# P's quadrant exchange split between SP and GpSimd in an attention kernel, with two reorderings

**Profiler page.** How to read it: one execution, slowest core, us unless ns; L and a number is a source line. 1 busy time by engine, 2 the same in 40 slices (tenths; PEclk the granted TensorE clock), 3 DMA queues, 4 the chain that set the end, 5 groups by cost and what they waited for, 6 DMA issues and landing times.

```text
span 625.3 us, 8906 instructions
## 1 busy us (share of the span) xinstructions
PE 573.3 (92%) x2651; PEld 469.0 (75%) x2651; DVE 487.6 (78%) x964; ACT 270.9 (43%) x494; POOL 151.5 (24%) x294
## 2 busy tenths in 40 slices
PE   6999799999999999999369799899999999996867
PEld 4678688888888888888258588688878788785745
DVE  5899597979797896979288596878779595966687
ACT  6635434535343444446042532534344435432652
POOL 0013050503223050503206050321406060503200
PEclk9989899999999999999769999999999999998999
DMA  8945455464554554554642456355445455464550
GB/s 267 322 145 163 143 156 155 144 160 147 124 180 98 161 142 131 174 168 169 176 118 70 124 143 176 119 141 166 111 141 154 126 172 147 135 186 153 192 169 35
DMA packets 64486, 95.44 MB, mean 153 GB/s; under 512 B 12560, under 2 KB 28304, under 8 KB 64208
## 3 DMA queue, kind: packets, MB, share of 16 engines
q1 hardware_dynamic: 54448, 80.47, 42.5%
q0 software_dynamic: 10016, 14.70, 8.5%
HBM read 68.38 MB, written 2.62 MB: 114 GB/s over the span
## 4 chain that ended last, share of the span: by engine, by line
DVE 28%; SPq 24%; PE 19%; issue 14%; DMA 11%; ACT 4%; DVEq 0%; ACTq 0%
SPq L296 21%; DMA raw<-wo_u_dram 4%; DMA raw<-ctx_u_dram 4%; DVE tp L1071 4%; DVE soft L1067 3%; DVE w_lo L953 3%; SPq L267 3%; DVE pt_lo L959 2%; PE ps L442 2%; PE pa L442 2%; PE pa L443 2%; PE pa L444 2%; PE ps L443 2%; PE ps L444 2%; DVE wk_lo L953 2%
## 5 line engine op out<-in xcount | busy, mean ns | idle before, releaser
L396 POOL DMA_DIRECT2D vx<-vx x256 | 132.2, 525 | 200.6 <-DVE vx L1019 193.9
L442 PE MATMUL pk<-ctx_hi,wk_lo 128*128 128x512 f32 x256 | 101.4, 396 | 15.3 <-DVE ctx_lo L953 15.3
L443 PE MATMUL pa<-ctx_lo,wv_hi 128*128 128x512 f32 x256 | 101.4, 396 | 0.0
L442 PE MATMUL pa<-ctx_hi,wv_lo 128*128 128x512 f32 x256 | 101.3, 396 | 0.0
L444 PE MATMUL pa<-ctx_hi,wv_hi 128*128 128x512 f32 x256 | 101.2, 395 | 0.0
L443 PE MATMUL pk<-ctx_lo,wk_hi 128*128 128x512 f32 x256 | 101.1, 395 | 0.0
L444 PE MATMUL pk<-ctx_hi,wk_hi 128*128 128x512 f32 x256 | 101.0, 394 | 0.0
L959 DVE TENSOR_TENSOR pt_lo<-soft,pt_hi 128x512 fp32r<-128x512 f32 x60 | 38.8, 688 | 61.4 <-ACT pt_hi L766 61.0
L717 ACT CAST w_hi<-raw 128x512 fp32r<-128x512 f32 x128 | 74.5, 619 | 27.3 <-DMA raw<-wo_u_dram 15.1
L953 DVE TENSOR_TENSOR w_lo<-raw,w_hi 128x512 fp32r<-128x512 f32 x128 | 80.1, 682 | 0.7 <-ACT w_hi L717 0.5
L757 ACT ACTIVATE soft<-soft,st 128x1024 f32<-128x1024 f32 x32 | 37.0, 1155 | 78.0 <-DVE st L1058 78.0
(11 more groups left out here) (182 smaller groups left out, 1066.9 us busy)
## 6 DMA issues: line engine op xcount, KB each, us to landing
raw<-wkv_u_dram SPq DMA_DIRECT2D x64, 256.0 KB, 2.9
raw<-wq_u_dram SPq DMA_DIRECT2D x64, 256.0 KB, 4.0
raw<-wo_u_dram SPq DMA_DIRECT2D x64, 256.0 KB, 4.2
soft<-tp SPq DMA_DIRECT2D x240, 64.0 KB, 2.1
raw<-ctx_u_dram SPq DMA_DIRECT2D x32, 256.0 KB, 4.0
vx<-vx POOLq DMA_DIRECT2D x256, 32.0 KB, 2.0
raw<-tab_i_dram SPq DMA_DIRECT2D x4, 258.0 KB, 4.1
maskt<-mask_dram SPq DMA_DIRECT2D x4, 256.0 KB, 5.7
```

Source lines behind the costliest of these rows:

```text
L396: pool.dma_start(vf[quad(c), a * 2 * P:(a + 1) * 2 * P], vt[quad(a), c * 2 * P:(c + 1) * 2 * P]).then_inc(v_in, 16)
L442: nc.tensor.matmul(acc, st_lo, mv_hi, start=first, stop=False)
L443: nc.tensor.matmul(acc, st_hi, mv_lo, start=False, stop=False)
```

**Timings so far.**

| what | value |
|---|---|
| median of three executions | 624.27 us (623.51 to 626.32) |
| the profiled execution: its time, its span | 627.34 us, 625.3 us |
| busy: PE, DVE, ACT, POOL | 573.3, 487.6, 270.9, 151.5 us |
| P transfers (L296): 240 of 64.0 KB, issue to landing | 2.1 us |
| V transfers (L396): 256 of 32.0 KB, one issue on POOL | 525 ns |
| PE waits for pt_lo at 320.86 us | 4.61 us |
| granted TensorE clock, 300 to 334 us (batch change) | 0.75 |
| granted TensorE clock, 122 to 266 us (steps of batch 0) | 1.00 |
| granted TensorE clock, 547 to 583 us (step 14 and the start of 15) | 0.91 |

**Computes.**

```python
def xattn(query, key, value, mask, wq, wk, wv, wo):      # query 2x64x1024, key = value = context 2x1024x1024
    q = rope((query @ wq) as 2 x 32 heads x 64 x 128)
    k = rope((key @ wk) as 2 x 8 heads x 1024 x 128)     # each shared by 4 query heads
    v = (value @ wv) as 2 x 8 heads x 1024 x 128
    attn = softmax(q @ k.T / sqrt(128) + mask)
    return (attn @ v) as 2 x 64 x 4096 @ wo

x = x + xattn(layernorm(x), ctx_4096, ctx_4096, mask, wq, wk, wv, wo)
x = x + autocorrelation(layernorm(x))                    # rfft, irfft, top 6 lags
x = x + lora_experts(layernorm(x))                       # 4 experts, top 2, rank 16
```

**Modification.** SP sends 8 of the 16 transfers of P and GpSimd the other 8, after the V transfers that stand before them in GpSimd's order. Each transfer moves one run of 2 KB per partition where it moved two of 1 KB, so P's rows come in another order, and the copies of O put this right. At the batch change six of the second half's eight context units are requested before P, where it was four. In step 14 the copies of O stand before the last four weight units, and the early weight units before V's second transpose.

```diff
--- before.py
+++ after.py
@@ -203,7 +203,7 @@
         xt_ps, xt_h, xt_l, seeded = sem("xt_ps"), sem("xt_h"), sem("xt_l"), sem("seeded")
         kproj, k_mul, k_rot, k_h, k_l = sem("kproj"), sem("k_mul"), sem("k_rot"), sem("k_h"), sem("k_l")
         vproj, vtr, v_in, v_h, v_l = sem("vproj"), sem("vtr"), sem("v_in"), sem("v_h"), sem("v_l")
-        p_tr, p_in = sem("p_tr"), sem("p_in")
+        p_tr, p_in, p_in_pool = sem("p_tr"), sem("p_in"), sem("p_in_pool")
         q_saved, q_back, o_saved, o_back, o_used = (
             sem(n) for n in ("q_saved", "q_back", "o_saved", "o_back", "o_used"))
         qproj, q_mul, q_rot, qtr, q_h, q_l = (sem(n) for n in ("qproj", "q_mul", "q_rot", "qtr", "q_h", "q_l"))
@@ -238,6 +238,8 @@
         QUAD = P // 4
         moves = tuple(itertools.product(range(4), range(4)))
 
+        p_moves = moves[0::2], moves[1::2]
+
         def quad(n):
             return slice(n * QUAD, (n + 1) * QUAD)
 
@@ -250,6 +252,13 @@
 
         def pt_view(t, i):
             return blk(t, i % 2).rearrange("p (c x i) -> p x c i", c=2, x=8)
+
+        def weighed_half(t):
+
+            return ps[:, 0:G * SQ].rearrange("p (h c t i) -> p t h c i", h=2, c=2, t=2)[:, t]
+
+        def o_half(dst, t):
+            return dst.rearrange("p (t h b c i) -> p t b h c i", t=2, h=2, b=B, c=2)[:, t, 1]
 
         def v_part(b):
             return vf.rearrange("p (a m i) -> p m a i", a=4, m=8)[:, 4 * b:4 * b + 4]
@@ -292,10 +301,8 @@
             def exchange_p(s):
 
                 sp.wait_ge(p_tr, 2 * s + 2)
-                for a, c in moves:
-                    sp.dma_start(soft[quad(c), :].rearrange("p (t a f) -> p t a f", t=2, a=4)[:, :, a],
-                                 tp[quad(a), c * UW:(c + 1) * UW].rearrange("p (t f) -> p t f", t=2)
-                                 ).then_inc(p_in, 16)
+                for a, c in p_moves[0]:
+                    sp.dma_start(blk(soft[quad(c), :], a), blk(tp[quad(a), :], c)).then_inc(p_in, 16)
 
 
             for n, kind, j in PROLOGUE:
@@ -331,10 +338,10 @@
                 load_unit(step.ctx(i), ctx_u[1, i])
             step = Step(HKV - 1, HKV - 1)
             load_wv(step, 0)
-            for i in range(4):
+            for i in range(6):
                 load_unit(step.ctx(i), ctx_u[1, CH + i])
             exchange_p(HKV - 1)
-            for i in range(4, CH):
+            for i in range(6, CH):
                 load_unit(step.ctx(i), ctx_u[1, CH + i])
             load_wk(step, 1)
             sp.wait_ge(masked, 4 * HKV)
@@ -396,6 +403,12 @@
                     pool.dma_start(vf[quad(c), a * 2 * P:(a + 1) * 2 * P],
                                    vt[quad(a), c * 2 * P:(c + 1) * 2 * P]).then_inc(v_in, 16)
 
+            def exchange_p(s):
+
+                pool.wait_ge(p_tr, 2 * s + 2)
+                for a, c in p_moves[1]:
+                    pool.dma_start(blk(soft[quad(c), :], a), blk(tp[quad(a), :], c)).then_inc(p_in_pool, 16)
+
             def save_q(m):
                 pool.wait_ge(q_h, 2 * m + 2)
                 pool.dma_start(q_d[m], qst[:, :]).then_inc(q_saved, 16)
@@ -415,20 +428,24 @@
             save_q(0)
             exchange_v(0, again=False)
             for s in range(HKV - 1):
+                exchange_p(s)
                 save_q(s + 1)
                 save_o(s)
                 exchange_v(s + 1)
             pool.wait_ge(q_saved, 16 * HKV)
             restore_q(HKV)
+            exchange_p(HKV - 1)
             save_o(HKV - 1)
             exchange_v(HKV)
             pool.wait_ge(o_saved, 16 * HKV)
             pool.dma_start(ost[:, :], o_d[0]).then_inc(o_back, 16)
             restore_q(HKV + 1)
+            exchange_p(HKV)
             exchange_v(HKV + 1)
             for s in range(HKV + 1, STEPS - 1):
                 restore_o(s)
                 restore_q(s + 1)
+                exchange_p(s)
                 exchange_v(s + 1)
             restore_o(STEPS - 1)
             pool.wait_ge(vproj, KB * STEPS - 1)
@@ -760,7 +777,8 @@
             def pt_his(s, quarters, first=False):
                 for i in quarters:
                     if i == 0:
-                        act.wait_ge(p_in, 256 * s + 256)
+                        act.wait_ge(p_in, 128 * s + 128)
+                        act.wait_ge(p_in_pool, 128 * s + 128)
                     if i >= 2 or not first:
                         act.wait_ge(pv, 4 * s + i - 1)
                     nc.scalar.copy(pt_view(pt_hi, i), p_part(i)).then_inc(pt_h, 1)
@@ -776,7 +794,8 @@
                 act.wait_ge(pv, 4 * s + 4)
                 if not first:
                     act.wait_ge(o_saved, 16 * s)
-                nc.scalar.copy(ost[:, :], ps[:, 0:G * SQ]).then_inc(o_raw, 1)
+                nc.scalar.copy(ost.rearrange("p (t a i) -> p a t i", t=2, a=4),
+                               ps[:, 0:G * SQ].rearrange("p (a t i) -> p a t i", a=4, t=2)).then_inc(o_raw, 1)
 
             oh = o_hi.rearrange("p (h b t) -> p b h t", h=G, b=B)
 
@@ -789,6 +808,11 @@
                 nc.scalar.copy(oh[:, 0], ost.rearrange("p (h t) -> p h t", h=G)).then_inc(o_h, 1)
 
             def o_hi_1(s):
+                act.wait_ge(pv, 4 * s + 4)
+                nc.scalar.copy(o_half(o_hi, 0), weighed_half(0))
+                nc.scalar.copy(o_half(o_hi, 1), weighed_half(1)).then_inc(o_h, 1)
+
+            def o_hi_1_last(s):
                 act.wait_ge(pv, 4 * s + 4)
                 nc.scalar.copy(oh[:, 1], ps[:, 0:G * SQ].rearrange("p (h t) -> p h t", h=G)).then_inc(o_h, 1)
 
@@ -876,10 +900,10 @@
                 o_hi_0(s, first=at == HKV)
                 q_his_1(s + 1)
                 pt_his(s, (2, 3))
+                o_hi_1(s)
                 if at == STEPS - 2:
                     last = Step(s + 1, s + 1)
                     w_units([(last.w_late(j), W_LATE + j) for j in range(W_LATE)], w_hi, None)
-                o_hi_1(s)
 
             step_1(HKV, HKV)
             with act.Fori(HKV + 1, STEPS - 2) as s:
@@ -900,7 +924,7 @@
             w_units([(step.w_last(1), 1)], w_hi, None)
             pt_his_last(s, (3,))
             w_units([(step.w_last(j), j) for j in range(2, 4)], w_hi, None)
-            o_hi_1(s)
+            o_hi_1_last(s)
             w_units([(step.w_last(j), j) for j in range(4, W_U)], w_hi, None)
 
             for j in range(CH // 2):
@@ -1088,6 +1112,11 @@
                                         ALU.subtract).then_inc(o_used, 1)
 
             def o_lo_1(s):
+                dve.wait_ge(o_h, 2 * (s - HKV) + 2)
+                nc.vector.tensor_tensor(o_half(o_lo, 0), weighed_half(0), o_half(o_hi, 0), ALU.subtract)
+                lo(o_half(o_lo, 1), weighed_half(1), o_half(o_hi, 1), o_l)
+
+            def o_lo_1_last(s):
                 lo(ol[:, 1], ps[:, 0:G * SQ].rearrange("p (h t) -> p h t", h=G), oh[:, 1], o_l,
                    (o_h, 2 * (s - HKV) + 2))
 
@@ -1205,13 +1234,13 @@
                         unit(step.w_early(j), w_hi, w_lo, j)
                     v_flip(s + 1, 1)
                 else:
+                    for j in range(W_LATE):
+                        unit(step.w_early(j), w_hi, w_lo, j)
                     v_flip(s + 1, 1)
+                    o_lo_1(s)
                     last = Step(s + 1, s + 1)
                     for j in range(W_LATE):
-                        unit(step.w_early(j), w_hi, w_lo, j)
-                    for j in range(W_LATE):
                         unit(last.w_late(j), w_hi, w_lo, W_LATE + j)
-                    o_lo_1(s)
 
             step_1(HKV, HKV)
             with dve.Fori(HKV + 1, STEPS - 2) as s:
@@ -1231,7 +1260,7 @@
             pt_los_last(s, (3,))
             for j in range(2, 4):
                 unit(step.w_last(j), w_hi, w_lo, j)
-            o_lo_1(s)
+            o_lo_1_last(s)
             for j in range(4, W_U):
                 unit(step.w_last(j), w_hi, w_lo, j)
```

**Effect.** The edit saved 4.3% of the run time.

The kernel takes 598.07 us (596.55 to 598.81) beside 624.75 us for the kernel before: 0.9569 of its time, with a 95% interval of 0.9539 to 0.9598. The profiled execution took 598.2 us, with a span of 596.4 us.

The account below looks back on a forecast made before the run. TensorE, busy for 573 of 625 us, was taken to bound the kernel, so only removing its waits and low clock pays. Terms 7.5 + 4 + 4 + 3.5 + 6.5 = 25.5 us, taken as 24: 600 us, range 593 to 609.

Parts of the forecast that it names:

- The middle steps of batch 0 earn nothing: Middle steps of batch 0: TensorE never waits there, so a faster exchange of P earns nothing.
- The batch change gives 7.5 us: Batch change: TensorE goes on after 3 to 4 us of waiting, not 9.65, and the splits behind move up: 7.5 us.
- GpSimd's half of P, sent behind V, comes in time: Batch change: GpSimd sends V until 300.6 us, so its half lands near 307 us, still before P is read.
- Elsewhere P is complete 3 to 5 us earlier: Outside the batch change: P is complete 3 to 5 us earlier, and SP's weights 5 us.
- Step 8 gives 4 us: Step 8: gives back 4 us of the 15.0 us of TensorE's waits for pt_lo.
- Steps 9 to 13 give 4: Steps 9 to 13: give back another 4 us of the 15.0 us of waits for pt_lo.
- step 0 gives 3.5: Step 0: the 3.3 us wait for the rotated Q, behind P in VectorE's order, goes, with some clock: 3.5 us.
- Step 14 gives 6.5, with O ahead of the weights: Step 14: O copied first leaves about 1.5 of 5.3 us wait; 15 matmuls run at full clock: 3.8 + 2.7 us.
- The strongest way to the other side, P later through GpSimd's queue,: GpSimd's issues behind V's 16 bring P later: 1 us more wait in ten steps, 634 us; chance of slower 0.02.

**Why the prediction held, and which of its terms were off.**

I forecast 600 us, and it was 598.07. The main cause is the split of P's 16 transfers between SP and GpSimd. (Of the 16 steps, 0 to 7 weigh with the softmax P of the first batch and 8 to 15 with that of the second; in steps 6 and 7, the batch change, the second context comes in; pt_lo is the remainder of P's split, which VectorE makes once P has landed.) With all 16 back on SP the kernel took 619.13 us; with the split alone, and the work otherwise ordered as before, it took 605.78, against 624.75 us before and 598.07 with everything. SP issues one transfer every 0.64 us, so 16 hold its queue and P's arrival for 10.2 us, and 8 for 5 us.

The Trainium skill says on the page "DMA: Bandwidth & Descriptors", section "Issuing engines are not separate DMA queues", that DMAs from several engines run on the same DMA engines, and that issuing from several saves only the issuing sequencer's time, which is usually small beside the DMA. The first half agrees with this trace: the split saves 5 us of issue and no landing time, which rose from 2.1 to 2.9 us. The second half holds for one transfer here and not for the row of them: an issue of 0.64 us is small beside a landing of 2.1 us, but 16 in a row are most of the 11.8 us from the first issue to the first read of P.

Point by point:

- *The middle steps of batch 0 earn nothing.* Right: P is read 7.7 to 8.0 us after the first issue in most of them in place of 11.9, and the five steps from 1 to 5 went from 168.8 to 168.0 us.
- *The batch change gives 7.5 us.* Measured 9.2 over steps 6 and 7. The mechanism was as told: SP is free 5 us earlier, the wait for the context units fell from 9.65 to 1.77 us where I had left 3 to 4 standing. I had named the order of the units and the split together; with four units ahead of P in place of six that wait was 3.14 us and the kernel took 599.45 us, not told from 598.07, so it is mostly the split.
- *GpSimd's half of P, sent behind V, comes in time.* Right at the batch change: issued by 294.3 us, read at 304.6.
- *Elsewhere P is complete 3 to 5 us earlier.* This failed in batch 1: it was 4.4 us in step 0, but 1.7 in step 8 and 0.8 to 3.1 in steps 9 to 13. There GpSimd is still sending V and then restores O and Q ahead of its half, so it starts 2.4 us behind SP; and a transfer of P lands in 2.9 us (median) where it took 2.1.
- *Step 8 gives 4 us.* Measured 1.9; this is the term that missed by more than half. The first of its waits for pt_lo fell from 2.29 to 0.59 us, the second only from 1.84 to 1.60. I had put the second down to weights behind P in SP's queue. The trace after shows what it hangs on:

```profile
336.29 1.29 DVE L983 TENSOR_TENSOR pt_lo<-soft,pt_hi 128x512 fp32r<-128x512 f32 x2 [4.24 <-ACT pt_hi L784]
...
339.66 0.69 DVE L1031 TENSOR_TENSOR krot<-krot,kswap 128x512 f32<-128x512 f32 x1
340.38 0.62 ACT L843 CAST k_hi<-krot 128x512 fp32r<-128x512 f32 x1 [0.48 <-DVE krot L1031]
...
342.32 1.29 DVE L983 TENSOR_TENSOR pt_lo<-soft,pt_hi 128x512 fp32r<-128x512 f32 x2
...
343.15 0.36 PE L459 MATMUL ps<-pt_hi,v_lo 128*128 128x256 f32 x1 [1.60 <-DVE pt_lo L983]
```

  This is the timeline of step 8 after. Between the first and the second pair of pt_lo VectorE rotates K in four operations, and ScalarE waits for it, not for a weight: 6.0 us from pt_lo to pt_lo, as it was 6.3 before (352.49 to 358.77 us), however early P lands. With all of P sent by GpSimd, and SP's queue free of it, the kernel took 625.42 us, no better than before: outside the batch change it is when P has landed that counts.
- *Steps 9 to 13 give 4, step 0 gives 3.5.* Both sized too small: 6.2 us in steps 9 to 12 alone, where after the change no wait of TensorE is left, and 5.0 in step 0, where a wait of 3.3 us went and the granted clock over the step rose from 0.96 to 1.00.
- *Step 14 gives 6.5, with O ahead of the weights.* Sized too large. With that order put back alone the kernel took 602.16 us, so it is worth 4.1 (5.5 between the two profiled executions, from step 13 on). In the profiled executions before and after both of its parts came as forecast: the wait fell from 5.3 to 1.3 us, and the 15 matmuls behind it took 3.5 us at full clock in place of 6.4. What I left out is what this uncovers: TensorE then waited 0.4 us for the softmax, and 2.2 in place of 1.4 us for VectorE ahead of the last layer norm.
- *The strongest way to the other side, P later through GpSimd's queue,* is what sending all of P from GpSimd showed: 625.42 us, with P read 11.6 to 14.9 us after it was ready outside the batch change. With half of it there, P landed sooner after it was ready than before in every step, so that did not come about.

The terms that were too large and those that were too small nearly cancel: 25.5 us by the sum, 28.9 between the two spans, 26.7 between the medians (the profiled execution of before was 2.6 us slower than its median). So the total bears out the mechanism, not each size.

**What to carry to other kernels.**

Where many small transfers leave one queue back to back, count issues times issue time, not bytes: half of them from a second queue is worth up to half of that, but only in the stages where something waits for the last one, so look for the waits first. Half was better than all: with all 16 on GpSimd (625.42 us) its own work delayed their start, and they landed in 4.4 us in place of 2.1, with SP's loads beside them. A wait in front of the matmuls can also cost clock behind it (15 matmuls took 6.4 us behind a wait of 5.3 us, 3.5 behind one of 1.3); an instruction that TensorE needs next should not stand behind a load in an engine's order.

**What the runs showed of the hardware.**

- The run length made no difference: with all of P on SP, packets went from 64,486 to 56,806 over the whole kernel with 2 KB runs, yet 16 transfers of 64 KB took SP 10.2 us to issue with 1 KB runs and 10.0 with 2 KB, and landed in 2.1 and 2.0 us (medians). With the split, the kernel took 598.65 us with 1 KB and 598.07 with 2 KB runs, and GpSimd's issue 536 and 498 ns.
- Two queues that send P at once do not keep the landing time of one: 2.9 us on SP and 2.8 on GpSimd, against 2.1 with all of P on SP and 4.4 with all on GpSimd. In the last case it went with SP's loads beside it: 2.1 us in a step where SP sent two loads just before, 5.0 in one with six, 7.4 at the batch change with ten. The Trainium skill ("DMA: Bandwidth & Descriptors", section "Anatomy of one DMA — SWDGE (gpsimd) path") puts a DMA on GpSimd's path at about 2.0 us plus its bytes at 436 GB/s; that is an estimate of 2.15 us for the 64 KB of one transfer of P and of 2.08 for the 32 KB of one of V. V's 2.0 us agree, and so do P's 2.1 in the step with two loads; the transfers with more company do not.
- The clock fell behind some waits of TensorE and not behind others: after the wait of 3.33 us in step 0 of the kernel before, the slots of 512-column matmuls were 0.43 us and went back to 0.23; after those of 2.29 and 1.84 us in its step 8 they were 0.23 throughout.
